# Windowed attention layers: values moved by SBUF transfers, a skewed state, feed-forward for two batches at once, the loop unrolled

### Which function is being tuned?

```python
def shift_tokens(t):
    a, s = jnp.split(t, 2, -1)
    s = jnp.pad(s, ((0, 0), (1, 0), (0, 0)))[:, :-1]
    return jnp.concatenate([a, s], -1)
...
def attn_layer(x, Wqkv, qs, ksc, Wo):
    ...
    q = l2norm(q) * qs
    k = l2norm(k) * ksc
    ...
    q = q * cos * scale + rotate_half(q) * sin * scale
    inv = 1.0 / scale
    k = k * cos * inv + rotate_half(k) * sin * inv
    out = local_attention(q, k, v)
    out = out.transpose(0, 2, 1, 3).reshape(b, n, INNER)
    return out @ Wo

def ffn_layer(x, g, bln, W1, b1, W2, b2):
    mu = x.mean(-1, keepdims=True)
    var = ((x - mu) ** 2).mean(-1, keepdims=True)
    xn = (x - mu) / jnp.sqrt(var + 1e-05) * g + bln
    hg = xn @ W1 + b1
    a, gate = jnp.split(hg, 2, -1)
    return a * jax.nn.gelu(gate, approximate=False) @ W2 + b2
...
for i in range(DEPTH):
    x = attn_layer(shift_tokens(x), Wqkv[i], q_scale[i], k_scale[i], Wo[i]) + x
    x = ffn_layer(shift_tokens(x), ln_g[i], ln_b[i], W1[i], b1[i], W2[i], b2[i]) + x
```

### What was edited?

The values are copied once to SBUF in token order, and nine transfers per group bring them to the rows at which the transposed probabilities of their windows lie; the probabilities then leave PSUM in two copies. The value product has one matmul for each window position and head, over two windows at once. The state is stored with its upper 64 features one token later, so that shifted and unshifted reads are slices of it. The feed-forward takes two sequences at once (512 columns); the centring is one matmul, the layer-norm bias goes into the hidden bias, and the gate is activated straight from PSUM. The clamp of the norms moves to GpSimd, and a square of the root's iteration to ScalarE. All loops are unrolled and run by slots, one group per slot. The rotation tables are built during the global attention.

```diff
+WINDOW_LAG = 4
+VALUE_RING, WINDOW_RING = 3, 4
...
+def value_moves():
+
+    moves = []
+    for t in range(TT):
+        for w in range(NW):
+            if w > 0:
+                moves.append((WIN * (w - 1), 2 * WIN, t, 2 * WIN * t, w))
+            else:
+                moves.append((0, WIN, t, 2 * WIN * t + WIN, 0))
+                if t > 0:
+                    moves.append((P - WIN, WIN, t - 1, 2 * WIN * t, 0))
+    return moves
...
+            def move_values(n):
+
+                u, to = n % VALUE_RING, n % WINDOW_RING
+                sp.wait_ge(S["v_set"], n + 1)
+                wait(sp, "o_mm", n - WINDOW_RING + 1)
...
+                for r, rows, t, d, w in MOVES:
+                    sp.dma_start(vw[d:d + rows, to, w, :], v[r:r + rows, u, t, :]).then_inc(S[f"mv_v{to}"], 16)
...
-                        for t in range(TT):
-                            dst = (pT0, pT1)[t]
-                            for w in range(NW):
-                                k0, s0, q0 = (w - 1) * WIN, t * 2 * WIN, w * WIN
-
-                                if w == 0:
-                                    moves = [(s0 + WIN, WIN, dst, 0, 0)] + [(s0, WIN, pT0, P - WIN, P)] * t
-                                elif k0 % (2 * WIN) == 0:
-                                    moves = [(s0, 2 * WIN, dst, k0, q0)]
-                                else:
-                                    moves = [(s0, WIN, dst, k0, q0), (s0 + WIN, WIN, dst, k0 + WIN, q0)]
-                                for r, n, to, d0, c0 in moves:
-                                    last = act.activation(to[d0:d0 + n, :, c0:c0 + WIN], src[r:r + n, :, q0:q0 + WIN], ACT.Copy)
+                    for t in range(TT):
+                        rows = slice(2 * WIN * t, 2 * WIN * (t + 1))
+                        last = act.activation(pT[rows, :, t, :], PS[rows, 6, :].rearrange("p (h n) -> p h n", h=HG), ACT.Copy)
...
-                            for t, q0, probs in ((0, 0, pT0), (1, P, pT1)):
-                                for e in range(2):
-                                    h = 2 * a + e
-                                    n = probs.shape[2]
-                                    last = pe.matmul(PS[e * DH:(e + 1) * DH, 2, a * N + q0:a * N + q0 + n],
-                                                     v[:, 1 - parity, gj, t, h * DH:(h + 1) * DH], probs[:, h, :],
-                                                     start=(t == 0), stop=(t == 1), skip_group_check=True)
+                    wait_windows(pe, n)
+                    out2 = PS[:, 2, :].rearrange("p (a t n) -> p a t n", a=PR, t=TT)
+                    for a in range(PR):
+                        for w in range(NW):
+                            q = slice(w * WIN, (w + 1) * WIN)
+                            for e in range(2):
+                                h = 2 * a + e
+                                last = pe.matmul(out2[e * DH:(e + 1) * DH, a, :, q], vw[:, n % WINDOW_RING, w, h * DH:(h + 1) * DH], pT[:, h, :, q],
+                                                 start=True, stop=True, skip_group_check=True)
...
+            def skewed(bank, weights, data, first, final):
+
+                for rows, c in ((lower, 1), (upper, 0)):
+                    last = pe.matmul(PS[rows, bank, 0:N + 1], weights[:, rows], data[:, c:c + N + 1], start=first, stop=final, skip_group_check=True)
+                return last
...
+                for c in range(2 * NG):
+                    last = skewed(4, wo[:, c, :], oT[:, f % 2, c, :], c == 0, c == 2 * NG - 1)
...
+            def hidden(p, half, c, bank, name):
+                c0, n = FCH[c]
+                pe.matmul(PS[0:n, bank, :], w1[:, half * FI + c0:half * FI + c0 + n], xn, start=True, stop=True).then_inc(S[name], 1)
...
-                act.activation(xh[lower, :], state(lower, b, 0), ACT.Copy)
-                act.activation(xh[upper, :], state(upper, b, 1), ACT.Copy).then_inc(S["xh_set"], 1)
+                act.activation(xh[:, i % 2, :], xs[:, i % B, 0:N], ACT.Copy).then_inc(S["xh_set"], 1)
...
-                dve.scalar_tensor_tensor(out=xn[:, :], in0=rs, scalar=-0.5, in1=rs, op0=ALU.mult, op1=ALU.mult).then_inc(S["f_n1"], 1)
...
-                dve.tensor_tensor(var[:, :], xn[:, :], var[:, :], ALU.mult).then_inc(S["f_n2"], 1)
...
-                dve.scalar_tensor_tensor(out=rs, in0=var[:, :], scalar=1.5, in1=rs, op0=ALU.add, op1=ALU.mult).then_inc(S["f_rs"], 1)
...
+                    dve.scalar_tensor_tensor(out=rlog, in0=PS[:, 7, :], scalar=1e-5, in1=rsq, op0=ALU.add, op1=ALU.mult).then_inc(S["f_n2"], 1)
+                    dve.wait_ge(S["f_n2"], j + 1)
+                    dve.scalar_tensor_tensor(out=rsq, in0=rlog, scalar=-1.5, in1=r0, op0=ALU.add, op1=ALU.mult).then_inc(S["f_rs"], 1)
...
-                dve.tensor_scalar(hg[0:n, c, 0:N], PS[0:n, 7, 0:N], vec[0:n, 2 + c:3 + c], None, ALU.add)
-                dve.tensor_copy(hg[0:n, c, N:], PS[0:n, 7, N:]).then_inc(S["f_hgc"], 1)
...
+                act.activation(hT[0:n, c, :, 1:N + 1], PS[0:n, (4, 7, 4)[c], :].rearrange("p (u n) -> p u n", u=2), ACT.Gelu,
+                               bias=vec[0:n, p // 4 % 2, 3 + c:4 + c]).then_inc(S["f_gate"], 1)
...
+                dve.scalar_tensor_tensor(out=mine, in0=PS[0:n, (7, 4, 7)[c], :].rearrange("p (u n) -> p u n", u=2), scalar=vec[0:n, l % 2, c:c + 1],
+                                         in1=mine, op0=ALU.add, op1=ALU.mult).then_inc(S["f_h"], 1)
...
-            with eng.Fori(4, ITERS) as i:
-                body(i)
...
+            for s in range(SLOTS):
+                body(s)
```

More of the change, by code:

```diff
@@ L33 @@
 ITERS = DEPTH * B
+GROUPS = NG * ITERS
+PAIRS = ITERS // 2
+SLOTS = GROUPS + 15
+WINDOW_LAG = 4
+VALUE_RING, WINDOW_RING = 3, 4
 FI = int(D * 4 * 2 / 3)
@@ L201, in bass_dual_attention, with group, pair, wait_windows @@
         block = ctx.enter_context(nc.Block())
[L204 to L219, removed]
         def wait(eng, name, value):
-            if not isinstance(value, int) or value > 0:
+            if value > 0:
                 eng.wait_ge(S[name], value)
-        def sweep(eng, body):
-            for i in range(4):
-                body(i)
-            with eng.Fori(4, ITERS) as i:
[L231 to L243, removed]
+        def group(n):
+            return 0 <= n < GROUPS
+        def pair(s, at):
+            return (s - at) // 8 if s >= at and (s - at) % 8 == 0 and (s - at) // 8 < PAIRS else None
+        def wait_windows(eng, n):
+            eng.wait_ge(S[f"mv_v{n % WINDOW_RING}"], MOVED * (n // WINDOW_RING + 1))
         def slots(body):
@@ L282, in _, with load_piece @@
             sp.dma_start(mask_f, A["c_mask"]).then_inc(S["ld_tables"], 16)
-            sp.dma_start(w_raw[:, 0:QKV], A["L0_ffn_Wqkv"][0]).then_inc(S["ld_raw"], 16)
+            def load_piece(l, k):
+                piece = slice(k * PIECE, (k + 1) * PIECE)
+                sp.dma_start(w_raw[:, piece], A["L0_ffn_Wqkv"][l][:, piece]).then_inc(S[f"ld_raw{k}"], 16)
+            for k in range(B):
+                load_piece(0, k)
             hd = DH // 2
@@ L316, in _ @@
             load_w2(0)
[L317 to L332, removed]
+            for k in range(B):
+                sp.wait_ge(S["split_lo"], k + 1)
+                load_piece(1, k)
+            def move_values(n):
+                u, to = n % VALUE_RING, n % WINDOW_RING
+                sp.wait_ge(S["v_set"], n + 1)
+                wait(sp, "o_mm", n - WINDOW_RING + 1)
+                if n == 0:
+                    sp.wait_ge(S["cleared"], 1)
+                for r, rows, t, d, w in MOVES:
+                    sp.dma_start(vw[d:d + rows, to, w, :], v[r:r + rows, u, t, :]).then_inc(S[f"mv_v{to}"], 16)
+            for s in range(GROUPS + 16):
+                if group(s):
+                    move_values(s)
+                l, at = divmod(s, NG * B)
+                if at % NG == 3 and l + 2 < DEPTH:
+                    sp.wait_ge(S["split_lo"], B + s // NG + 1)
+                    load_piece(l + 2, at // NG)
+                if at == 4 and 1 <= l < DEPTH:
+                    sp.wait_ge(S["f_y"], B * l)
+                    load_wo(l)
+                if at == 11 and 1 <= l < DEPTH:
+                    sp.wait_ge(S["f_am"], 3 * 4 * l)
+                    load_w1(l)
+                if at == 13 and 1 <= l < DEPTH:
+                    sp.wait_ge(S["f_y2"], B * l)
+                    load_w2(l)
             o_t = out.rearrange("b (t p) d -> p (b t) d", p=P)
@@ L413, in _ @@
             slots(g_body)
[L415 to L421, removed]
@@ new lines, in _, with body @@
+            pool.wait_ge(S["cleared"], 1)
+            def body(s):
+                n = s - 1
+                if group(n):
+                    k = n % 2
+                    pool.wait_ge(S["guess_set"], n + 1)
+                    pool.tensor_tensor(newton[:, 0, :], guess[:, k, :], guess[:, k, :], ALU.mult).then_inc(S["nw1_set"], 1)
+                    pool.wait_ge(S["nw1_set"], n + 1)
```

(124 more changed lines are left out.)

694 lines of the change are left out of this document (331 added, 363 removed).

### What does the profiler show before the change?

One profiled execution on the slowest core, in us unless ns is written; L12 is line 12 of the kernel. 1 busy time (PEld: TensorE's weight loads), 2 busy tenths in 40 slices (PEclk: granted clock), 3 DMA queues, 4 the chain that ended last, 5 costly groups with the idle time before them and its releaser, 6 DMA issues. The chain is left out here.

```text
span 2340.5 us, 54506 instructions
## 1 busy us (share of the span) xinstructions
PE 1886.5 (81%) x17058; PEld 1430.5 (61%) x17250; DVE 1851.1 (79%) x3103; ACT 1860.0 (79%) x4786; POOL 1468.5 (63%) x1830
## 2 busy tenths in 40 slices
PE   7999967888878787787878778787877878787776
PEld 2444446666666666666666666666666666666664
DVE  4423346988889898988989898898989889898983
ACT  1433448888988889898888989888898988889894
POOL 3221156776767677677767767676776767677671
PEclk9956888999999999999999999999999999999997
DMA  4000000000001000000000010000000000000000
GB/s 123 1 1 1 28 1 2 1 2 1 0 9 36 0 0 0 0 15 30 0 0 0 9 36 0 0 0 0 10 35 0 0 0 2 13 3 0 0 0 19
DMA packets 29057, 21.97 MB, mean 9 GB/s; under 512 B 14148, under 2 KB 27090, under 8 KB 28114
## 3 DMA queue, kind: packets, MB, share of 16 engines
q1 hardware_dynamic: 29010, 21.35, 3.0%
HBM read 20.29 MB, written 1.05 MB: 9 GB/s over the span
## 5 line engine op out<-in xcount | busy, mean ns | idle before, releaser
L674 ACT ACTIVATE arena<-PS 32x128 f32<-32x128 f32 (+1 forms) x2112 | 569.4, 270 | 190.0 <-PE PS L1161 166.0
L468 POOL TENSOR_TENSOR arena<-arena 128x1024 f32<-128x1024 f32 x192 | 471.6, 2456 | 3.3 <-DVE arena L890 3.3
L438 POOL TENSOR_TENSOR arena<-arena,rinv 128x512 f32<-128x512 f32 x192 | 200.1, 1042 | 423.8 <-DVE rinv L883 419.5
L463 POOL TENSOR_TENSOR arena<-arena,rn 128x512 f32<-128x512 f32 x384 | 412.3, 1095 | 25.4
L1126 PE MATMUL PS<-arena 128*64 128x160 f32 (+1 forms) x3072 | 232.2, 293 | 229.1 <-ACT arena L599 208.6
L875 DVE TENSOR_TENSOR arena<-PS,rot 128x512 f32<-128x512 f32 x384 | 247.2, 685 | 158.0 <-ACT arena L596 156.0
L1126 PEld LDWEIGHTS PS<-arena 128*64 128x64 f32 x3072 | 185.6, 137 | 275.0 <-ACT arena L599 250.5
L1152 PE MATMUL PS<-arena 128*32 128x128 f32 x6144 | 214.0, 281 | 108.2 <-issue 99.6
L890 DVE TENSOR_TENSOR arena<-PS,rot 128x512 f32<-128x512 f32 x384 | 239.9, 667 | 1.2 <-POOL arena L468 1.2
L905 DVE TENSOR_REDUCE ss<-arena 128x16 f32<-128x1024 f32 x192 | 232.0, 1208 | 0.0
L596 ACT ACTIVATE arena<-PS 128x512 f32<-128x512 f32 x384 | 208.9, 595 | 23.8 <-POOL arena L428 10.1
(11 more groups left out here) (153 smaller groups left out, 4670.2 us busy)
## 6 DMA issues: line engine op xcount, KB each, us to landing
w_raw<-in_L_ffn_Wqkv SPq DMA_DIRECT2D x7, 1536.0 KB, 7.2
wo<-in_L_ffn_Wo SPq DMA_DIRECT2D x6, 512.0 KB, 3.7
w<-in_L_ffn_W SPq DMA_DIRECT2D x6, 341.0 KB, 2.8
result<-x_tok SPq DMA_DIRECT2D x4, 256.0 KB, 2.5
x_tok<-in_L_attn_x SPq DMA_DIRECT2D x1, 896.0 KB, 5.5
w<-in_L_ffn_W SPq DMA_DIRECT2D x6, 128.0 KB
arena<-in_c_rot SPq DMA_DIRECT2D x1, 256.0 KB, 10.2
arena<-in_c_mask SPq DMA_DIRECT2D x1, 256.0 KB, 11.4
```

The costliest lines, as they stand in the source:

```text
L438: pool.tensor_tensor(p2, p2, rinv[:, k, :].unsqueeze(2).to_broadcast([P, TT * HG, 2 * WIN]), ALU.mult).then_inc(S["pn_set"], 1)
L463: pool.tensor_tensor(dst, src, norm.to_broadcast([P, TT, HG, DH]), ALU.mult).then_inc(S["qn_set"], 1)
L468: pool.tensor_tensor(t1[:, k, :], t1[:, k, :], t2, ALU.add).then_inc(S["add_set"], 1)
L674: last = act.activation(to[d0:d0 + n, :, c0:c0 + WIN], src[r:r + n, :, q0:q0 + WIN], ACT.Copy)
```

### How long did it take before?

| what | value |
|---|---|
| median of 3 runs | 2324.63 us (2312.2 to 2328.04) |
| the profiled execution's own time | 2342.57 us |
| its span | 2340.5 us |
| TensorE matmul (PE) busy | 1886.5 us, 81% |
| TensorE weight load (PEld) busy | 1430.5 us, 61% |
| VectorE (DVE) busy | 1851.1 us, 79% |
| ScalarE (ACT) busy | 1860.0 us, 79% |
| GpSimd (POOL) busy | 1468.5 us, 63% |
| DMA | 21.97 MB, mean 9 GB/s |

### What happened to the run time?

The edit cost 1.9% of the run time.

The kernel after takes 2365.17 us (median of 4 runs, 2348.91 to 2377.13), the kernel before 2319.26 us beside it. The ratio is 1.019 with a 95% interval of 1.012 to 1.027: slower by about 2%, where 2075 us were forecast. Some executions of a kernel fall into a slower state with a lower granted clock; ratios are formed from the fast ones alone.

A forecast was written before the change was run, and what follows sets the result against it. ScalarE and VectorE were taken to set the pace before, TensorE (8.6 us) after; with some waiting 8.9 us a group, 1709 us for 192 groups, plus about 365 us outside, gave 2074 us; predicted 2075 us, range 1970 to 2190.

The forecast's parts named there:

- ScalarE and VectorE busy for about 7 us each: Layer loop, per group: each falls from 9.1 us, ScalarE by scatter and table loads, VectorE by about 2 us of work.
- TensorE for 8.6: Layer loop, per group: TensorE rises from 8.2 us to 8.6 and becomes the longest engine.
- GpSimd for near 7: Layer loop, per group: GpSimd, at 7.3 us before the change, stays near 7 us.
- 0.4 for the narrow value product: TensorE's value product: 16 instructions in 1.20 us become 32 shorter ones, adding 0.4 us a group.
- a step of 2.475 us that VectorE was to lose: One small Newton step on VectorE, 2.475 us per batch, part of about 2 us a group saved.
- 6 us had been allowed for all outside the loop: Time outside the layer loop: about 371 us before, about 365 us after.
- with some waiting left I take 8.9 us a group: Layer loop: a group falls from 10.26 us to 8.9, TensorE's 8.6 plus some waiting; 1709 us for 192 groups.
- The halved table loads: ScalarE's feed-forward for two batches halves the table loads, two of 1.283 us per batch, saving 0.3 us a group.
- The strongest way to a slower end: Narrow matmuls cost as much each as wide: TensorE 9.4 us, group 10.6, kernel 2400 us; slower by over 1% 0.08.
- in place of 3.9: The nine transfers replacing the scatter: about 0.43 us each on the queue's engine, 3.9 us a group, in parallel.

### Why was the prediction wrong?

The work came out nearly as sized. The prediction said that a group would keep ScalarE and VectorE busy for about 7 us each, TensorE for 8.6 and GpSimd for near 7. A group of the kernel after takes 84.56 / 8 = 10.57 us, and the busy shares from 1000 to 1300 us, 201, 200, 245 and 195 of 300, make that 7.1, 7.1, 8.6 and 6.9 us. TensorE's hit is luck: its 8.6 was 8.2 plus 0.4 for the narrow value product, but that product took 1.15 us against 1.20, and a group without feed-forward kept TensorE busy for 5.90 us against 5.94 before. What rose was TensorE's time in the groups with feed-forward, where some matmuls ran at a granted clock of 0.50. One reading was wrong and did little harm: a step of 2.475 us that VectorE was to lose was not that much work. It began just behind an addition of GpSimd, and a product of the same size took 0.42 us in the kernel before:

```profile
1025.03 2.55 POOL L468 TENSOR_TENSOR arena<-arena 128x1024 f32<-128x1024 f32 x1
1025.38 2.48 DVE L811 SCALAR_TENSOR_TENSOR shared<-var,shared 128x256 f32<-128x256 f32 x1
...
1028.53 0.42 DVE L815 TENSOR_TENSOR var<-shared 128x256 f32<-128x256 f32 x1
```

Its successor for two sequences met the addition again and took 2.6 us. The first scores came 18 us earlier, at 320 us, where 6 us had been allowed for all outside the loop.

The step that failed is "with some waiting left I take 8.9 us a group", 0.3 us over the busiest engine. The wait is 1.9 us. Over 192 groups the missing 1.7 us make 321 us, and the miss was 290; the first sequences are shorter, and over all groups the mean is 10.44 us, which makes 296. The busy times of the kernel before could pass for its pace because two engines were busy for 89% of the time there. With both emptied, the pace went to a chain of waits, and the prediction never laid out that chain from the diff.

The main cause is the order of the work in the new loop. ScalarE now copies the probabilities, takes the exponential, the root of the norms, the squares and the query copy, and TensorE may begin the key transposes only then, since both transposes share one bank. ScalarE copies the keys, and TensorE forms the scores and transposes the next probabilities, which ScalarE must copy first. That ring takes 7.89 us in a group without feed-forward in its path, while no engine is busy for more than 6.8 of it (in a group ahead of any feed-forward GpSimd for 6.5, ScalarE for 6.0, TensorE for 5.9 and VectorE for 5.7). Four runs show it. The kernel before with its loop unrolled and the values moved by transfers, but in the old order and with the old feed-forward, took 2133.5 us (ratio to before 0.913, VectorE busy 98%), so the transfers, the narrow matmuls and the unrolled program cost nothing that shows, and a group without feed-forward took 6.98 us. Eight groups of the kernel after take 10.8 us more than there, and 7.3 us of that is the longer ring. With the root moved behind the key copies in the new kernel, GpSimd's order changed to suit, and no work changed, it took 2265 us in place of 2365 (part of that from the meeting of VectorE and GpSimd told below). With feed-forward left out and a bank of its own for the key transposes, a group fell from 7.89 to 7.58 us, and with the late root to 7.15, so these two links are 0.74 of the 0.91 us.

The ring alone is shorter than the 8.9 us that were forecast; what lifts the mean to 10.57 us is that the pieces of feed-forward stand in it. Feed-forward for two sequences saves work on ScalarE and VectorE, as forecast, but with the output projection and the change of sequence it adds 21.4 us to eight plain groups, where the old one added 11.1 to the longer groups of the kernel before and 17.9 to the short ones of the kernel with the value moves alone. The halved table loads are an example: ScalarE was idle a third of the time, and yet leaving out the two loads of 1.283 us, with the GELU, gave back 116 us over 24 pairs, as TensorE's gate products and the next exponential wait behind them. The loads themselves are 62 us of that; the clock rose with it from 0.95 to 0.97, and how the rest divides was not measured.

Two things that the prediction did not have add to it. TensorE waited 3.23 us for the gate, and then ran at a granted clock of 0.50, the 1.2 GHz level, so that scores of 1.08 us took 1.82. Useless matmuls in these waits brought the loop's clock from 0.95 to 0.99 and the time down by 57 us, and together with the late root the kernel took 2216 us, so that the two gains nearly add. The Trainium skill, "TensorE: Matmul & The Clock Gate", section "What's actually happening", says of this clock that "the default state is throttled, and activity releases the throttle"; the traces here agree (0.50 after the wait, 0.99 over the loop with the waits filled).

VectorE's subtraction for the next sequence met GpSimd's 2.54 us addition and took 2.57 us while TensorE waited; at the start of its slot it took 0.64 us, and the kernel took 2335 us, 30 us less (49 us by the ratios to the kernel before), though the clock of its loop was 0.92. The Trainium skill, "SBUF — State Buffer", section "Who interferes with whom", says that a VectorE operation with two SBUF inputs contends with a GpSimd operation that reads SBUF, that the port pair they share is an exclusive lock, and that the order of issue decides which of them blocks. The rows agree: begun 0.25 us behind GpSimd's addition it took 2.57 us, ending 0.28 us after it, and 0.43 us where the order kept them apart.

The strongest way to a slower end that the prediction gave, narrow matmuls as dear as wide ones, did not occur: 32 took 1.15 us, 16 wide ones 1.20. The nine transfers took 5.7 us of the queue's engine in the group read, in place of 3.9, and no engine waited for them.

What stays open is how the excess of feed-forward divides among its pieces, and whether the feed-forward for two in the old order would beat 2133 us; that was not tried. In the kernel without feed-forward, with both links taken out, 0.17 us of the plain group is left unexplained, and GpSimd is then busy for 6.6 of 7.15 us. Cutting one 3.6 us output projection into halves in two groups gave 38 us, more than TensorE's idle time in those groups was expected to hide (24 to 36 us).

### What carries over to other kernels?

Before forecasting what freed busy time is worth, lay out from the new program order the ring of waits that leads from one step of the loop to the same point of the next, and add up its links: here 7.89 us, with no engine busy for more than 6.8 of it. Then add the pieces that only some steps have, here up to 5.4 us in a group. An idle share of a third is no slack for work that stands in the ring, while the same work behind the last link costs less: 0.42 us of root put there shortened a plain group by 0.35 us. When an engine is freed, look at what it will wait for, what its waits do to TensorE's clock, and which VectorE operations now meet GpSimd.

### What did the runs show of the hardware?

The value product with 32 matmuls of 64 columns took 1.15 us and 16 of 128 to 160 columns 1.20 us. Adding 23 useless matmuls for each pair made the kernel faster by 57 us. Leaving out 62 us of table loads (and the GELU, for the identity) gave 116 us, while the clock of the loop rose from 0.95 to 0.97. With transfers from SBUF to SBUF at some 57 GB/s beside them, ScalarE's copies of 64 x 512 took 591 ns against 588 before. VectorE's subtraction of 128 x 256 with two SBUF inputs took 2.57 us beside GpSimd's addition and 0.43 us apart from it.
